# First norm of a convolution-attention-scan kernel: the weights' maximum ahead of the gathered statistics, a Newton step with one dependent instruction less, the first tile shared by three engines

### What does this kernel compute?

```python
q, k, v = (conv_same(gn(x), W, b) for W, b in ((Wq, bq), (Wk, bk), (Wv, bv)))
attn = softmax(einsum('bhqf,bhkf->bhqk', q, k))          # along each row of the image
x = x + einsum('bhqk,bhkf->bhqf', attn, v)
# second part: a scan over W, from the right; conv_col has 5 taps along H
h = 0
for w in reversed(range(128)):
    h = relu(conv_col(gn(x)[:, :, w] + h) + b); g[:, :, w] = h
x = x + g
# gn: one mean and variance for each image and channel, over H and W; (v - m) / sqrt(var + 1e-5)
```

### Which lines change?

`weights_max` moves ahead of the wait for the gathered statistics. The two instructions that follow the maximum (`weights_top`, `weights_inverse`) stand between those that form the variance's inverse. In `corrected` the rows `over` take the root as a second factor, and a `scalar_tensor_tensor` multiplies them by (square - 3), so that `step` is gone; this holds for both norms. The first tile's high half was written by ScalarE (upper rows) and GpSimd (lower rows) and its full form `xn` by ScalarE; now VectorE writes the upper rows of the high half, ScalarE the lower rows, and GpSimd the full form in two instructions. The bf16 copy of the identity moves from VectorE, after the weights for v are split, to ScalarE, ahead of the first norm's root. TensorE's filler products `WARM[1]` (4) and `WARM[2]` (5) now both stand behind the product for the weights' maximum.

```diff
@@ gpsimd
-            nc.gpsimd.tensor_scalar(xh[0][:, TP // 2:TP, inner_cols], raw[:, 0, TP // 2:TP], sc1[:], bi1[:], ALU.mult,
-                                    ALU.add).then_inc(hi0_rest, 1)
+            half = TP // 2
+            nc.gpsimd.tensor_scalar(xn[:, 0, 0:half], raw[:, 0, 0:half], sc1[:], bi1f[:], ALU.mult, ALU.add).then_inc(xn0_ok, 1)
+            nc.gpsimd.tensor_scalar(xn[:, 0, half:TP], raw[:, 0, half:TP], sc1[:], bi1[:], ALU.mult, ALU.add).then_inc(xn0_ok, 1)
             pool.wait_ge(raw_in[1], 16)
             nc.gpsimd.tensor_scalar(xn[:, 1], raw[:, 1], sc1[:], bi1[:], ALU.mult, ALU.add).then_inc(xn1_ok, 1)
             scale_qk()
@@ scalar
             nc.scalar.activation(preload[:, 0:1], eps[:], ACT.Sqrt)
+            act.wait_ge(ident_ok, 1)
+            nc.scalar.activation(identb[:], ident[:], ACT.Copy).then_inc(identb_ok, 1)
             root(0)
             nc.scalar.activation(preload[:, 1:2], eps[:], ACT.Exp)
             act.wait_ge(gn1_ok, 1)
             act.wait_ge(consts, 1)
-            normalise(0, 0, 0)
+            act.wait_ge(raw_in[0], 16)
+            nc.scalar.activation(xh[0][:, TP // 2:TP, DIL:DIL + W], raw[:, 0, TP // 2:TP], ACT.Identity, bias=bi1[:],
+                                 scale=sc1[:]).then_inc(hi0_rest, 1)
             hi(1, 1)
             normalise(2, 2, 0)
@@ vector
                 nc.vector.tensor_scalar(gst[:, 2:3], gst[:, 1:2], EPS, None, ALU.add).then_inc(eps_added, 1)
                 if which == 0:
+                    weights_top()
                     nc.vector.tensor_scalar(base[0][:, 1:4], signs[:], gst[:, 0:1], -0.5 * X_SCALE, ALU.mult, ALU.mult).then_inc(base_ok, 1)
 ...
                 dve.wait_ge(eps_added, which + 1)
-                nc.vector.reciprocal(inverse, gst[:, 2:3]).then_inc(inverse_ok, 1)
+                nc.vector.reciprocal(gst[:, 4:5], gst[:, 2:3]).then_inc(inverse_ok, 1)
                 if which == 0:
-                    weights_max()
+                    weights_inverse()
+
+            def corrected(which, done):
+                root, inverse, square = (gst[:, i:i + 1] for i in range(3, 6))
+                dve.wait_ge(inverse_ok, which + 1)
+                dve.wait_ge(std_ok, which + 1)
+                nc.vector.tensor_scalar(square, root, root, inverse, ALU.mult, ALU.mult).then_inc(square_ok, 1)
                 dve.wait_ge(base_ok, 3 + which)
-                dve.wait_ge(inverse_ok, which + 1)
-                nc.vector.tensor_scalar(over[which][:], base[which][:], inverse, None, ALU.mult).then_inc(over_ok, 1)
-
-            def corrected(which, done):
-                root, inverse, square, step = (gst[:, i:i + 1] for i in range(3, 7))
-                dve.wait_ge(std_ok, which + 1)
-                link(nc.vector.tensor_scalar(square, root, root, inverse, ALU.mult, ALU.mult))
-                link(nc.vector.tensor_scalar(step, square, 3.0, root, ALU.subtract, ALU.mult))
+                nc.vector.tensor_scalar(over[which][:], base[which][:], inverse, root, ALU.mult, ALU.mult).then_inc(over_ok, 1)
+                dve.wait_ge(square_ok, which + 1)
                 dve.wait_ge(over_ok, which + 1)
-                nc.vector.tensor_scalar(affine[which][:], over[which][:], step, None, ALU.mult).then_inc(done, 1)
+                nc.vector.scalar_tensor_tensor(affine[which][:], square.to_broadcast(over[which].shape), 3.0, over[which][:],
+                                               ALU.subtract, ALU.mult).then_inc(done, 1)
@@ vector, main sequence
             last_parts(0, bst[:, 3:len(PIECES), :])
+            weights_max()
             scales1()
-            weight_scales()
+            dve.wait_ge(raw_in[0], 16)
+            dve.wait_ge(consts, 1)
+            dve.wait_ge(gn1_ok, 1)
+            nc.vector.tensor_scalar(xh[0][:, 0:TP // 2, DIL:DIL + W], raw[:, 0, 0:TP // 2], sc1[:], bi1f[:], ALU.mult,
+                                    ALU.add).then_inc(hi0_first, 1)
+            dve.wait_ge(wmax_inv, 1)
 ...
             split_weights(for_v, 2)
-            dve.wait_ge(ident_ok, 1)
-            nc.vector.tensor_copy(identb[:], ident[:]).then_inc(identb_ok, 1)
             lo(2, 2)
@@ tensor
             gather(0)
-            keep_warm(WARM[1])
             pe.wait_ge(ones_ok, 1)
             pe.wait_ge(wmax_part, 2)
             nc.tensor.matmul(ps_o[:, 0:2], ones[:], wm[:, 0:2], start=True, stop=True).then_inc(wmax_all, 1)
-            keep_warm(WARM[2])
+            keep_warm(WARM[1] + WARM[2])
```

More of the change, by code:

```diff
@@ L152, in build @@
         first = sb("first", [P, 2])
-        gst = sb("gst", [P, 7])
+        gst = sb("gst", [P, 6])
         gr_hi = sb("gr_hi", [P, 2, COLS + 2], F16)
@@ L235, in build @@
         ident_ok = sem("ident_ok"); ones_ok = sem("ones_ok")
-        wmax_part = sem("wmax_part"); wmax_all = sem("wmax_all"); wmax_inv = sem("wmax_inv"); scale_chain = sem("scale_chain"); unscale_ok = sem("unscale_ok")
+        wmax_part = sem("wmax_part"); wmax_all = sem("wmax_all"); wmax_top = sem("wmax_top"); wmax_inv = sem("wmax_inv"); scale_chain = sem("scale_chain"); unscale_ok = sem("unscale_ok")
         wh_ok = sem("wh_ok"); split_ok = sem("split_ok")
         chain = sem("chain"); bn1 = sem("bn1")
-        gn_in = sem("gn_in"); gn_rows = sem("gn_rows"); std_ok = sem("std_ok"); agg_ok = sem("agg_ok"); own_ok = sem("own_ok"); base_ok = sem("base_ok"); eps_added = sem("eps_added"); inverse_ok = sem("inverse_ok"); over_ok = sem("over_ok"); inner_ok = sem("inner_ok"); gn1_ok = sem("gn1_ok"); gn2_ok = sem("gn2_ok")
-        xn_done = sem("xn_done"); xn1_ok = sem("xn1_ok"); hi0_rest = sem("hi0_rest"); hi_done = sem("hi_done"); lo_done = sem("lo_done")
+        gn_in = sem("gn_in"); gn_rows = sem("gn_rows"); std_ok = sem("std_ok"); agg_ok = sem("agg_ok"); own_ok = sem("own_ok"); base_ok = sem("base_ok"); eps_added = sem("eps_added"); inverse_ok = sem("inverse_ok"); square_ok = sem("square_ok"); over_ok = sem("over_ok"); inner_ok = sem("inner_ok"); gn1_ok = sem("gn1_ok"); gn2_ok = sem("gn2_ok")
+        xn_done = sem("xn_done"); xn0_ok = sem("xn0_ok"); xn1_ok = sem("xn1_ok"); hi0_first = sem("hi0_first"); hi0_rest = sem("hi0_rest"); hi_done = sem("hi_done"); lo_done = sem("lo_done")
         qk_mm = sem("qk_mm"); v_mm = sem("v_mm"); kk_done = sem("kk_done"); qk_done = sem("qk_done"); factors = sem("factors"); qk_factors = sem("qk_factors"); qkl_done = sem("qkl_done"); qk_scales = sem("qk_scales")
@@ L370, in scale_qk @@
                 nc.gpsimd.tensor_scalar(unscale_v[:], top, 1.0 / (W_TOP * X_SCALE * V_SCALE), None, ALU.mult).then_inc(unscale_ok, 1)
-            inner_cols = slice(DIL, DIL + W)
             pool.wait_ge(consts, 1)
@@ L488, in normalise @@
                 act.wait_ge(raw_in[g], 16)
[L489 to L493, removed]
+                act.wait_ge(lo_done, g - 1)
+                if g < NG - 1:
+                    nc.scalar.activation(xn[:, s % 2], raw[:, g], ACT.Identity, bias=bi1[:], scale=sc1[:]).then_inc(xn_done, 1)
                 else:
                     half = TP // 2
[L496 to L501, removed]
+                    nc.scalar.activation(xn[:, s % 2, 0:half], raw[:, g, 0:half], ACT.Identity, bias=bi1[:], scale=sc1[:])
+                    nc.scalar.activation(xn[:, s % 2, half:TP], raw[:, g, half:TP], ACT.Identity, bias=bi1l[:],
                                          scale=sc1[:]).then_inc(xn_done, 1)
@@ L510, in hi @@
                     return
-                act.wait_ge(xn_done, g)
+                act.wait_ge(xn_done, g - 1)
                 if not isinstance(g, int) or g >= 4:
@@ L691, in gathered @@
                 dve.wait_ge(agg_ok, which + 1)
-                inverse = gst[:, 4:5]
                 nc.vector.tensor_scalar(gst[:, 2:3], gst[:, 1:2], EPS, None, ALU.add).then_inc(eps_added, 1)
                 if which == 0:
+                    weights_top()
                     nc.vector.tensor_scalar(base[0][:, 1:4], signs[:], gst[:, 0:1], -0.5 * X_SCALE, ALU.mult, ALU.mult).then_inc(base_ok, 1)
@@ L750, in weights_max, with weights_top, weights_inverse @@
                                         apply_absolute_value=True).then_inc(wmax_part, 1)
-            def weight_scales():
+            def weights_top():
                 dve.wait_ge(wmax_all, 1)
-                link(nc.vector.tensor_scalar(wm[:, 2:4], ps_o[:, 0:2], 1e-30, None, ALU.max))
+                nc.vector.tensor_scalar(wm[:, 2:4], ps_o[:, 0:2], 1e-30, None, ALU.max).then_inc(wmax_top, 1)
+            def weights_inverse():
+                dve.wait_ge(wmax_top, 1)
                 nc.vector.reciprocal(wm[:, 4:6], wm[:, 2:4]).then_inc(wmax_inv, 1)
-                dve.wait_ge(wmax_inv, 1)
             def qk_factors_first():
@@ L807, in lo @@
             def lo(g, s):
-                dve.wait_ge(hi_done, g + 1)
                 if g == 0:
+                    dve.wait_ge(hi0_first, 1)
                     dve.wait_ge(hi0_rest, 1)
-                    dve.wait_ge(xn_done, 1)
```

(8 more changed lines are left out.)

### Where does the old version spend its time?

The page is one execution under the profiler, slowest core; times in us unless marked ns, Lnnn a source line. Parts: engine busy times, 40 slices in busy tenths (PEclk is TensorE's granted clock), DMA queues, the critical chain, the costliest instruction groups (busy, mean ns, idle before and its releaser), DMA issues.

```text
span 130.0 us, 4785 instructions; the slowest of 8 cores (129.2 to 130.0 us)
## 1 busy us (share of the span) xinstructions
PE 118.8 (91%) x2036; PEld 82.2 (63%) x1868; DVE 96.3 (74%) x407; ACT 89.0 (68%) x169; POOL 44.8 (34%) x81
## 2 busy tenths in 40 slices
PE   2968896999999998997988999999999999999991
PEld 1323352775867756884466887777777777777760
DVE  5878796378998989888775667777676776767662
ACT  4008897799999759993099997888786959542000
POOL 6922967308803215981052022313122131300200
PEclk9999999999999999999998569999999999999997
DMA  3999402211011111100000001010101001010101
GB/s 119 195 329 321 138 26 68 63 35 39 27 56 44 31 55 31 45 0 5 0 0 8 0 0 45 1 47 0 47 0 49 0 3 47 0 47 0 46 1 42
DMA packets 5545, 6.53 MB, mean 50 GB/s; under 512 B 1138, under 2 KB 3892, under 8 KB 5524
## 3 DMA queue, kind: packets, MB, share of 16 engines
q1 hardware_dynamic: 5332, 6.04, 15.5%
q0 software_dynamic: 192, 0.20, 0.5%
HBM read 3.57 MB, written 1.08 MB: 36 GB/s over the span
## 4 chain that ended last, share of the span: by engine, by line
PE 71%; DVE 12%; ACT 6%; issue 3%; POOL 3%; DMA 2%; SPq 0%; DVEq 0%; ACTq 0%; POOLq 0%
PE ps_qk L1032 9%; PE ps_t L1259 6%; PE ps_s L1259 6%; PE ps_v L989 5%; PE ps_o L1259 4%; PE ps_qk L1259 4%; PE ps_x L1259 4%; PE ps_v L1259 4%; PE ps_t L1099 3%; PE ps_o L989 3%; DMA qq<-qkl 2%; DVE bst L782 2%; PE ps_t L1088 2%; POOL pl L424 2%; PE ps_t L1094 2%
## 5 line engine op out<-in xcount | busy, mean ns | idle before, releaser
L387 POOL TENSOR_TENSOR qkl<-qk,qq 128x512 f16<-128x512 f32 x8 | 9.4, 1170 | 18.8 <-ACT qk L526 10.8
L1292 PEld LDWEIGHTS <-wsh 128*128 128x128 f16 x127 | 12.5, 98 | 0.0
L1284 PEld LDWEIGHTS <-wsh 128*128 128x128 f16 x127 | 12.2, 96 | 0.0
L866 DVE TENSOR_REDUCE nmax<-ps_s 128x8 bf16<-128x1024 f32 x8 | 9.7, 1217 | 3.2 <-PE ps_s L1060 3.2
L625 ACT ACTIVATE res<-xo,wtb 64x128 f32<-64x128 f32 x16 | 8.1, 509 | 5.6 <-POOL og L457 5.5
L1002 PE MATMUL ps_s<-blank 128*128 128x512 f16 x28 | 8.1, 445 | 2.3 <-DVE blank L719 2.3
L595 ACT ACTIVATE xlh<-xo,affine 64x128 f16<-64x128 f32 x15 | 9.1, 604 | 1.4 <-DVE affine L714 1.1
L447 POOL TENSOR_TENSOR xrl<-xr,xrh 128x128 f16<-128x128 f32 x7 | 2.9, 421 | 17.9 <-ACT xr L595 17.9
L540 ACT ACTIVATE gst<-gst,eps 128x1 f32<-128x1 f32 x2 | 0.6, 295 | 12.3 <-DVE gst L690 12.3
L457 POOL TENSOR_TENSOR og<-og,res 128x264 f32<-128x264 f32 x7 | 5.2, 739 | 10.4 <-ACT og L636 10.3
L595 ACT ACTIVATE xl<-xo,affine 64x128 f32<-64x128 f32 x14 | 8.4, 602 | 0.2
(11 more groups left out here) (339 smaller groups left out, 520.2 us busy)
## 6 DMA issues: line engine op xcount, KB each, us to landing
raw<-x_taps SPq DMA_DIRECT2D x8, 256.0 KB, 7.0
out<-og SPq DMA_DIRECT2D x8, 132.0 KB, 2.3
xo<-x_rows SPq DMA_DIRECT2D x3, 256.0 KB, 2.9
kk<-kk SPq DMA_DIRECT2D x16, 32.0 KB, 1.9
qq<-qkl SPq DMA_DIRECT2D x16, 32.0 KB, 1.9
kl<-qkl SPq DMA_DIRECT2D x10, 32.0 KB, 1.9
wtb<-w_conv SPq DMA_DIRECT2D x1, 289.0 KB, 5.5
xo<-x_rows SPq DMA_DIRECT2D x2, 128.0 KB, 5.1
```

The source lines that it names most:

```text
L387: nc.gpsimd.tensor_tensor(qkl[s][:], qk[s % 2][:], qq[s][:], ALU.subtract).then_inc(qkl_done, 1)
L866: nc.vector.tensor_reduce(nmax[s][:], ps_s[:], AX_X, ALU.max, negate=True).then_inc(max_done, 1)
L1284: nc.tensor.ldweights(wsh[:, 0, :])
L1292: nc.tensor.ldweights(wsh[:, 0, :])
```

### What were the times without the change?

| what | value |
|---|---|
| time, median of 3 runs | 132.46 us (132.05 to 132.82) |
| the profiled execution's own time | 132.06 us |
| its span on the slowest core (core 5) | 130.0 us; the 8 cores 129.2 to 130.0 |
| busy share: TensorE, VectorE, ScalarE, GpSimd | 91%, 74%, 68%, 34% |
| mean granted TensorE clock of core 5 | 0.967 |
| chain that ended last | TensorE 71%, VectorE 12%, ScalarE 6%, issue 3%, GpSimd 3%, DMA 2% |

### Did it help?

The kernel needs nearly the same time, 0.44% less.

| | before | changed |
|---|---|---|
| median | 132.32 us (131.81 to 133.05, 20 runs) | 131.76 us (131.08 to 133.14, 20 runs) |
| ratio of the times | | 0.9956, 95% interval 0.9936 to 0.9975 |
| profiled execution, its own time | 132.06 us | 131.60 us |
| span of the slowest core; all cores | 130.0; 129.2 to 130.0 | 129.6; 128.3 to 129.6 |

What follows compares the result with a forecast made beforehand. It held the first norm's chain of short dependent VectorE instructions, not throughput, to be the bound where the change acts. 0.35 us (first norm) + 0.25 us (second) = 0.6 us, 132.46 to 131.85 us; 8 in 10 between 131.3 and 132.5.

Steps and rivals of the forecast that it cites:

- The forecast for the first norm: First norm: `affine` about 0.5 us earlier, then `wh`, `wlo`, `xl` and the first convolution's end about 0.35 us earlier.
- the gains are kept to the end: After the first norm: TensorE is nearly full later, so what the chain gains early should stay; no separate size.
- the reduction of the weights costs nothing ahead of the gathered statistics: First norm: the 0.43 us reduction leaves the chain for VectorE's wait for the gathered rows.
- two small instructions: First norm: the two instructions on the maximum move in front of `affine`, about 0.15 us; behind it 0.3 us made room.
- the wait for the weights' transfer: Ahead of the statistics: `weights_max` waits; if this and GpSimd's work each cost 0.4 us net, 132.9 us; slower 0.08.
- the Newton step: First norm: `step` goes, 0.25 us from its start to that of `affine`.
- VectorE's part of the first tile costs some of the gain: Behind the first `affine`: VectorE writes half of the first tile, about 0.35 us, where moved instructions freed 0.3 us.
- ScalarE isn't last: First tile: ScalarE gains nothing at once, its table load running to 11.82 us, but has two instructions less.
- Second norm, 0.25 us forecast: Second norm, chain the scan waits for: `step` goes, `over` stands behind the root beside `square`; about 0.25 us gained.
- GpSimd's longer work: First tile: it delays `xl`; if this and the weights' wait each cost 0.4 us net, 132.9 us; slower 0.08.
- The identity's copy: It leaves VectorE where TensorE isn't waiting for VectorE; nothing counted for it.

### Why was the prediction right in its total and wrong in parts of its sum?

Forecast were 131.85 us and 0.6 us of gain; measured were 131.76 us and 0.58 us (ratio 0.9956, 0.9936 to 0.9975). The gain comes from two places. In the first norm it isn't that the first convolution starts earlier: its first product starts 2.91 us after the aggregate of the gathered statistics in both kernels (medians of 8 cores). It is that a wait inside the convolution is gone. From its first product to its eviction it took 2.83 us and now takes 2.30. Before, on all 8 cores, VectorE stood idle for 0.47 us ahead of the weights' rest `wlo`, and TensorE for 0.45 us behind it; in the changed kernel neither waits for it, on any core. In the second norm the chain is shorter: the scan's first input starts 1.89 us after the aggregate instead of 2.06.

Counted from the last statistics, so that aggregates held up by the change count too, the shifted scores came 0.29 us earlier (12.41 us instead of 12.70) and the scan's first input 0.45 us earlier (55.39 instead of 55.84). The interval of the measured gain holds this, 0.33 to 0.85 us; the rest of the 0.58 us isn't accounted for. With the second norm alone put back, which leaves the first norm as in the full change, the scores came only 0.13 us earlier than before, so the first norm's share is 0.1 to 0.3 us. Between the scores and the second aggregate nothing changed: 41.08 us (median) in every kernel.

That the total came within 0.02 us is therefore in part luck. The forecast for the first norm was `affine` 0.5 us earlier, two instructions of 0.3 us moved away and 0.35 us of new work, and from this `wh`, the weights' high half, 0.35 us earlier. By these terms it is 0.5 + 0.3 - 0.35 = 0.45 us, and the sum 0.7 us. Measured from the aggregate, `wh` started 0.20 us earlier, took 0.70 us instead of 0.48 beside GpSimd, and so ended where it did before. The forecast took all that follows to move by one amount, and it had no term for the wait ahead of `wlo`. Nor does the profile name its cause: it puts the wait down to `w_scale`, which had ended. What starts at that moment is GpSimd's 128x512 instruction, 0.76 us long there and 1.62 us in the changed kernel, where VectorE ran first; that GpSimd held VectorE up is likely, but no run tests it.

**That the gains are kept to the end: borne out for the second norm, open for single parts of the first.** The scan took 64.59 us before, 64.40 in the changed kernel and 64.62 with the new Newton step alone (64.38 to 64.62 over all seven kernels), so it didn't grow as its input came earlier. With the second norm's step put back alone the ratio to the kernel before was 0.9974, 0.24 us more than the full change; with the new Newton step alone it was 0.9971, 0.38 us less than before. The ratios' intervals are 0.3% to each side, so these times don't tell the parts apart. With the new Newton step alone the eviction came 0.18 us earlier, but the shifted scores came 12.69 us behind the statistics, as before (12.70).

**That the reduction of the weights costs nothing ahead of the gathered statistics: wrong, and this was the largest term of the sum.** The prediction took its 0.43 us off the chain, gave 0.15 back for two small instructions, and named the wait for the weights' transfer only as the way to a slower kernel. Where the weights were there in time, `affine` ended 1.65 to 1.69 us after the aggregate instead of 2.06; 0.19 us of this is the Newton step's (1.87 us with that alone, 0.25 us forecast), which leaves 0.2 us for the reduction. But on 3 of 8 cores of the profiled execution the weights landed late (6.3 to 6.8 us after their issue, against 5.7 to 6.2), and the aggregate, which stands behind the reduction on VectorE, started 0.50, 0.48 and 0.12 us late. With the maximum back in its old place and all else changed, the kernel took 131.95 us, ratio 0.9958 (0.9922 to 0.9995), too wide an interval to tell 0.2 us apart. The traces do: from the statistics to the end of `affine` it took 2.45 us on average over 32 cores with the early maximum and 2.46 us over 16 cores with the late one, both with the new Newton step. It can cost more than its wait, too: on one core the weights took 7.5 us to land, TensorE stood idle for 1.34 us ahead of the product for the maximum, its granted clock fell to 0.50 for the next stretch, and the eviction came 2.15 us later than on a core that wasn't held up. The trace of the kernel before showed how little room there was: the weights landed 5.5 to 6.3 us after their issue at 3.05 us, thus at up to 9.4 us, VectorE gets to the reduction at about 9.1 us, and the aggregate, which starts at 9.7 to 9.8 us on most cores, comes 0.43 us behind the reduction's start; so a landing later than 9.3 us costs time.

**That VectorE's part of the first tile costs some of the gain: wrong in sign.** The prediction charged 0.35 us for it against 0.3 us for the two instructions moved, and from `affine` to the end of the convolution it expected more time than before. Measured, that stretch is 3.53 us instead of 3.69, and 3.89 us with only the first tile written as before (132.03 us, ratio 0.9979, interval 0.9951 to 1.0006; by the stages the eviction comes 0.30 us later behind the aggregate, 5.55 against 5.25 us). What was missed: an early `affine` finds ScalarE in a table load of 1.28 us that starts with the root, so with the old tile ScalarE started 0.5 us after `affine` was ready, wrote three instructions in a row, and VectorE waited 1.04 us for the last. Moving `xn` to GpSimd takes that out of the way. The prediction had seen the table load and said that ScalarE isn't last; that holds only with the shared tile. The maximum and the step together, without the shared tile, bring the eviction no further than the step alone, 5.55 and 5.57 us. In the Trainium skill, "ScalarE: Activation LUTs", section "What ACT_TABLE_LOAD costs", a switch of sets is 1,283 ns of load and about 1,380 ns of drain. The trace agrees on the load, 1.28 us; the drain isn't in it: with the tile as before, the load starts 0.02 us behind the activation before it and the next activation 0.02 us behind the load, and the measurement decides.

**Second norm, 0.25 us forecast, 0.17 us measured: mechanism right, size off.** The prediction took `step` off the chain and with it the full distance from `step` to `affine`. But `over` with two factors takes 0.28 us and now lies in the chain: `affine` starts 0.39 us behind its start. From the start of `square` to that of `affine` it is 0.58 us, before 0.56. The gain is that `square` no longer stands behind `over` (0.13 us) and that the last instruction is shorter, 0.16 us against 0.23.

**GpSimd's longer work, named as a risk: real, but mostly without effect.** The prediction feared for `xl`, the rest of the first tile. GpSimd's full form of the second tile took 1.62 us instead of 0.76 on 7 of 8 cores, its last scale instruction ended 5.42 us behind the end of `affine` instead of 4.46 (medians), and so the first rest started 1.85 us behind the eviction instead of 1.60. With two of its instructions moved away the rest started at 1.62 us again, but TensorE's shifted scores came no earlier (6.56 us behind the eviction, 6.32 in the full change), and the ratio was 0.9958. On one core GpSimd's halves of the first tile ran 0.86 and 0.96 us instead of 0.68 and 0.58; VectorE then waited 0.48 us for them, its own `xl` took 1.15 us instead of 0.68, and the eviction came 4.29 us behind `affine`, 0.76 us more than on the others. That was the execution's slowest core, 129.6 us, and the only one of 32 profiled cores with the shared tile where this happened.

**The identity's copy: right to count nothing, as far as seen.** No run moved the copy alone. With the first tile written as before, it took 6.50 us from the eviction to the shifted scores with the copy on ScalarE and 6.53 with it on VectorE; but this stretch varies by 0.3 us between kernels (6.25 to 6.56).

**Could a higher TensorE clock in the scan explain it? Only a small part.** Over 56 cores of seven kernels the scan's length falls with the core's granted clock, by 12.3 us for 1.00 of clock (fit, correlation -0.81). The mean clock was 0.9753 for the kernel before (34 runs, those beside the experiments) and 0.9782 for the changed one (19 runs), 0.0029 apart: 0.04 us. The time is that of the slowest core, so the lowest clock of each run counts more: on average 0.957 and 0.962, about 0.06 us. Among the runs in which no core's clock lay under 0.955, the medians still differ by 0.55 us: 132.24 us (21 of 34) and 131.69 us (18 of 19). In single executions the effect is larger: in the profiled ones the scan took 0.19 us less on the median core, at a mean clock of 0.982 against 0.975.

### What carries over to other kernels?

Before an instruction is moved into an idle gap of an in-order engine, compare when its input lands, on every core and with its spread, with the time of the gap: what is free on one core's trace holds up the critical chain on another's. When a chain gets shorter, follow the time to where its consumer starts and through what comes behind: here the convolution started no earlier, and the gain was a wait inside it. When a chain that releases several engines gets shorter, look at what each of them is doing at the new time of release (here a table load), since the gain counts only for those that are free. And for effects of 0.2% compare stages between two events of the same core: most repeat within 0.02 us where the times of whole runs spread by 1%. Start them at an event that the change can't move (here the end of the statistics, not the aggregate), and end them at one that all later work waits for.

### What did the runs show of the hardware?

- VectorE and GpSimd lengthen each other's instructions, and the loss falls now on one, now on the other. On 7 of 8 cores of the changed kernel `wh` (128x384) took 0.70 us beside GpSimd's 0.68 us for half a tile; on core 0 GpSimd took 0.86 us and `wh` 0.48, although both started as far behind the aggregate as on core 3, within 0.01 us. GpSimd's 128x512 instruction took 1.62 us while VectorE ran `wlo` and `xl`, both with two tensors read, and 0.76 us before, where VectorE stood idle for 0.47 us beside it and `wlo` then took 0.76 us instead of 0.62. In the Trainium skill, "SBUF — State Buffer", section "Who interferes with whom", the two engines' shared port pair is an exclusive lock; the trace agrees in direction: the overlaps are 0.46 us of `wlo` and 0.68 us of `xl` (core 2), 1.14 us together, of which GpSimd lost 1.62 - 0.76 = 0.86 us, and it ended 0.56 us behind `xl`.
- The landing of the same 289 KB of weights, issued at 3.05 us on every core, varied from 5.5 to 7.5 us over seven executions of 8 cores.
- The slower of the pair of 32 KB transfers that TensorE waits for at 22 us took 2.7 to 3.1 us to land in the kernel before, 2.5 to 2.9 us in the changed one, and 2.7 to 3.9 us with two of GpSimd's instructions moved behind its rest. The scores' start followed the issue of the pair by 3.1 to 3.7 us on 54 of 56 cores, with no fixed relation to GpSimd's work.
- On the one core where TensorE stood idle for 1.56 and 1.34 us close together (between 7.9 and 11.3 us of the span), the granted clock was 0.50 from 12 to 14 us and 0.67 from 14 to 16, though it worked on filler products from 11.5 us on; nine of them took 3.6 us, on other cores 2.1. With idle stretches of 0.67 and 1.01 us on another core the clock stayed at 1.00.
